# Other extra columns in the projections, attention weights in halves, and a reordered first and last slot, in a graph attention kernel

## What was changed

Projection block 0 has two further columns in all slots but the very first, and block 1 has none. The attention weights are made in two halves, and the context of a slot waits for each half. In the first slot the transposes of the adjacency and of the next input stand behind the splits of the projections. In the last slot the second linear half stands between the two score halves, one split of the values goes from VectorE to GpSimd, and the tail's context does its first half ahead of fewer warm-up transposes.

```diff
-    WARM_LAST = 18
+    WARM_LAST = 6
-    FURTHER = (((2, 4), (8, 12)), ((6, 10), (14, 16)), ((0, 0), (0, 0)))
+    FURTHER = (2, 0, 0)
...
-                            wide = S + further(s, c)
+                            wide = S + FURTHER[c]
...
             def context(s):
                 context_bank_free(s)
-                pe.wait_ge(p_lo_ready, s.done(NS, NS))
                 for i in range(NS):
                     for j in range(NS):
-                        context_part(s, i, j)
+                        if i == 0:
+                            pe.wait_ge(p_lo_ready, s.done(NS, j + 1))
+                        for a, b in PASSES:
...
                 linear(s, 0)
...
-                linear(s, 1)
-                scores(s, 0)
+                if is_last(s):
+                    scores(s, 0)
+                    linear(s, 1)
+                else:
+                    linear(s, 1)
+                    scores(s, 0)
                 scores(s, 1)
...
             def last():
+                context_bank_free(LAST)
+                pe.wait_ge(p_lo_ready, LAST.done(NS, 1))
+                for i in range(NS):
+                    for a, b in PASSES:
+                        context_pass(LAST, i, 0, a, b)
                 for _ in range(WARM_LAST):
                     nc.tensor.transpose(spare[:, 0:P], ident[:, :], ident[:, :])
-                context_bank_free(LAST)
-                for j in range(NS):
-                    pe.wait_ge(p_lo_ready, LAST.done(NS, j + 1))
-                    for i in range(NS):
-                        context_part(LAST, i, j)
+                pe.wait_ge(p_hi_ready, LAST.done(NS, NS))
+                for i in range(NS):
+                    context_pass(LAST, i, 1, "hi", "hi")
+                    context_pass(LAST, i, 1, "hi", "lo")
+                pe.wait_ge(p_lo_ready, LAST.done(NS, NS))
+                for i in range(NS):
+                    context_pass(LAST, i, 1, "lo", "hi").then_inc(ctx_done, 1)
...
             def weigh(s):
-                dve.wait_ge(exp_ready, s.done(NS, NS))
-                nc.vector.tensor_tensor(expd[:, :, :], expd[:, :, :], adj_t[:, s.stream],
-                                        ALU.mult).then_inc(weighed_ready, NS)
...
+                for j in range(NS):
+                    weigh_block(s, j)
+                    split_p_block(s, j)
...
             def last_slot(s):
...
                 add_bias(s, 0)
+                add_residual_late(prev, 0)
+                split_hl_late(s, 0)
+                mask_scores(s, 0)
+                add_residual_late(prev, 1)
+                weigh_block(s, 0)
                 add_bias(s, 1)
-                add_residual_late(prev)
-                mask_scores(s, 0)
-                split_hl_late(s, 0)
-                split_hl_late(s, 1)
+                split_p_block(s, 0)
...
             def slot(s):
...
                 split_g(s, 0)
                 if is_first(s):
                     split_lin(0, range(NH))
-                if exists(nxt):
+                if not is_first(s):
                     transpose_h(nxt)
+                split_g(s, 1)
                 if is_first(s):
-                    transpose_adj(s)
-                split_g(s, 1)
+                    transpose_h(nxt)
...
                 split_g(s, 2)
+                if is_first(s):
+                    transpose_adj(s)
```

More of the change, by code:

```diff
@@ L412, in turned @@
                 return h[:, s.half].rearrange("p k s -> p (k s)")
-            def further(s, c):
-                return FURTHER[c][s.layer][s.half]
             def project(s, c):
@@ L477, in context_bank_free, with context_pass @@
                     pe.wait_ge(normed_ready if before.layer == 0 else centred_ready, before.done_layer(NS, NS))
[L479 to L486, removed]
             def context(s):
                 context_bank_free(s)
-                pe.wait_ge(p_lo_ready, s.done(NS, NS))
                 for i in range(NS):
                     for j in range(NS):
-                        context_part(s, i, j)
+                        if i == 0:
+                            pe.wait_ge(p_lo_ready, s.done(NS, j + 1))
+                        for a, b in PASSES:
+                            wide = HL if b == "hi" else H
+                            last = nc.tensor.matmul(ctx_ps[:, i, 0:wide], pt[a][:, j, i * P:(i + 1) * P],
+                                                    hl[b][:, j, 0:wide],
+                                                    start=(j == 0 and a == b), stop=(j == NS - 1 and b == "lo"))
+                    last.then_inc(ctx_done, 1)
+            def context_pass(s, i, j, a, b):
+                wide = HL if b == "hi" else H
+                return nc.tensor.matmul(ctx_ps[:, i, 0:wide], pt[a][:, j, i * P:(i + 1) * P], hl[b][:, j, 0:wide],
+                                        start=(j == 0 and a == b), stop=(j == NS - 1 and a == "lo"))
             def slot(s):
@@ L649, in last_slot @@
                 take_hl(s, 0)
-                take_hl(s, 1)
                 sum_block(before, 1)
                 exponent(s, 0)
+                take_hl(s, 1)
             def slot(s):
@@ L669, in slot @@
                     take_h(nxt)
-                if s.layer == 0:
+                if s.layer == 0 and not is_first(s):
                     copy_mask(s)
@@ L674, in slot @@
                 take_g(s, 2)
+                if is_first(s):
+                    copy_mask(s)
                 if s.first_quad and 1 <= s.phase <= NH:
@@ L881, in scale_last, with add_residual_late @@
                                                    ALU.add).then_inc(affine_ready, 1)
-            def add_residual_late(s):
+            def add_residual_late(s, i):
+                yi = zy[:, s.stream, i, :]
                 dve.wait_ge(x_res_loaded[s.stream], s.done_own(16, 16))
[L886 to L890, removed]
+                dve.wait_ge(affine_ready, s.done_layer(NS, i + 1))
+                nc.vector.scalar_tensor_tensor(yi, yi, 0.0, x_res[:, s.stream, i, :], ALU.max,
+                                               ALU.add).then_inc(resid_ready, 1)
             def last_slot(s):
@@ L966, in last @@
                 prev, before = LAST.shift(-1), LAST.shift(-2)
-                weigh_block(LAST, 0)
                 mask_scores(LAST, 1)
-                split_p_block(LAST, 0)
                 weigh_block(LAST, 1)
@@ L979, in last @@
                 out_scalars(prev)
-                add_residual_late(LAST)
+                for i in range(NS):
+                    add_residual_late(LAST, i)
                 measure(LAST)
@@ L1044, in slot @@
                 if is_last(s):
-                    return
+                    return split_hl(s, 1)
                 if outputs(before):
```

## What the kernel has to compute

```python
for l in range(2):
    m_left  = einsum('bsh,oh->bso', h, W_left[l])
    m_right = einsum('bsh,oh->bso', h, W_right[l])
    u_left  = einsum('bih,bjh->bij', h, m_left) / sqrt(H)
    u_right = einsum('bih,bjh->bij', h, m_right) / sqrt(H)
    u = u_left * adj_tri + u_left * diag_mask + u_right * swapaxes(adj_tri, 1, 2)
    e = exp(u) * adj
    attention = e / (e.sum(2, keepdims=True) + 1e-10)
    h_lin = einsum('bsh,oh->bso', h, W_lin[l]) + b_lin[l]
    h = relu(layer_norm(attention @ h_lin, ln_a[l], ln_b[l]))
out = layernorm(x + h)
```

## Where the time went without the edit

| What | Value |
|---|---|
| Median of 3 runs | 960.74 us (960.24 to 962.73) |
| Profiled execution | 961.21 us, its span in the trace 959.5 us |
| Busy share PE, DVE, ACT, POOL | 99%, 80%, 55%, 41% |
| Share of PE in the chain that ended last | 97% |
| Granted clock of TensorE, mean | 0.996 |
| Weights on VectorE, 128x512: multiply, round, subtract | 693, 428, 692 ns |
| The same as 128x256 (last slot only) | 420, 290, 426 ns |
| A "lo" split of 128x384 on GpSimd | 1210 ns |
| Projection block 2 (18 matmuls), nearly every slot | 2.06 us |

### Its profile

The page is one execution under the profiler, slowest core; times in us unless marked ns, Lnnn a source line. Parts: engine busy times, 40 slices in busy tenths (PEclk is TensorE's granted clock), DMA queues, the critical chain, the costliest instruction groups (busy, mean ns, idle before and its releaser), DMA issues.

```text
span 959.5 us, 18762 instructions
## 1 busy us (share of the span) xinstructions
PE 945.8 (99%) x6589; PEld 943.6 (98%) x6589; DVE 765.4 (80%) x1689; ACT 523.8 (55%) x1089; POOL 392.2 (41%) x422
## 2 busy tenths in 40 slices
PE   8999999999999999999999999999999999999995
PEld 8999999999999999999999999999999999999995
DVE  5887887778977788767897688877888778986787
ACT  4555655555546455455554565554655555554554
POOL 2223464235632355323563245622555315552252
PEclk9999999999999999999999999999999999999998
DMA  8743245233451334523444324533255332462101
GB/s 179 193 112 72 67 101 131 51 72 72 105 132 42 72 72 110 133 51 55 97 95 124 67 40 105 139 71 67 39 108 144 79 61 51 99 155 67 39 18 49
DMA packets 305453, 84.85 MB, mean 88 GB/s; under 512 B 268240, under 2 KB 305360, under 8 KB 305360
## 3 DMA queue, kind: packets, MB, share of 16 engines
q1 hardware_dynamic: 304016, 82.87, 38.3%
q10 hardware_dynamic: 1344, 0.79, 0.3%
HBM read 58.46 MB, written 25.17 MB: 87 GB/s over the span
## 4 chain that ended last, share of the span: by engine, by line
PE 97%; SPq 1%; DVE 1%; issue 0%; DMA 0%; POOL 0%; POOLq 0%; ACT 0%; DVEq 0%
PE proj L445 41%; PE proj L456 21%; PE score L467 21%; PE ctx_ps L482 14%; SPq L301 1%; DMA adj_tiles<-in_adj 0%; SPq L323 0%; SPq L346 0%; DVE stats L814 0%; POOL out_inv L1000 0%; DVE masked L777 0%; PE spare L407 0%; SPq L328 0%; DVE zy L825 0%; POOLq L85 0%
## 5 line engine op out<-in xcount | busy, mean ns | idle before, releaser
L581 ACT CAST g_hi<-proj 128x512 fp32r<-128x512 f32 x192 | 112.8, 588 | 157.4 <-PE proj L445 157.2
L1005 POOL TENSOR_TENSOR hl_lo<-hl_full,hl_hi 128x384 fp32r<-128x384 f32 x126 | 151.0, 1210 | 95.1 <-ACT hl_hi L586 95.1
L445 PE MATMUL proj<-ht_hi,wr_hi 128*128 128x256 f32 (+4 forms) x576 | 161.1, 280 | 0.0
L445 PE MATMUL proj<-ht_hi,wr_lo 128*128 128x256 f32 x576 | 160.5, 279 | 0.0
L445 PE MATMUL proj<-ht_lo,wr_hi 128*128 128x256 f32 x576 | 160.4, 279 | 0.0
L445 PE MATMUL proj<-ht_lo,wl_hi 128*128 128x256 f32 x576 | 159.8, 278 | 0.0
L445 PE MATMUL proj<-ht_hi,wl_lo 128*128 128x256 f32 x576 | 159.7, 278 | 0.0
L445 PE MATMUL proj<-ht_hi,wl_hi 128*128 128x256 f32 x576 | 159.7, 278 | 0.0
L762 DVE TENSOR_TENSOR g_lo<-proj,g_hi 128x512 fp32r<-128x512 f32 x192 | 129.1, 672 | 13.3 <-ACT g_hi L581 11.9
L456 PE MATMUL proj<-wt_hi,ht_hi 128*128 128x384 f32 x384 | 128.9, 336 | 1.3 <-DVE g_lo L762 1.3
L467 PE MATMUL score<-g_lo,ht_hi 128*128 128x384 f32 x384 | 129.3, 337 | 0.0
(11 more groups left out here) (107 smaller groups left out, 2324.8 us busy)
## 6 DMA issues: line engine op xcount, KB each, us to landing
x_res<-in_x SPq DMA_DIRECT2D x32, 384.0 KB, 3.9
z_rows<-zy SPq DMA_DIRECT2D x32, 384.0 KB, 2.4
tiles<-z_rows SPq DMA_DIRECT2D x128, 96.0 KB, 3.0
tiles<-in_x SPq DMA_DIRECT2D x124, 96.0 KB, 3.1
out<-zy SPq DMA_DIRECT2D x31, 384.0 KB, 2.9
adj_tiles<-in_adj SPq DMA_DIRECT2D x128, 64.0 KB, 2.6
adj_stage<-in_adj SPq DMA_DIRECT2D x32, 256.0 KB, 3.1
w_stage<-in_L_gnn_W_lin SPq DMA_DIRECT2D x2, 576.0 KB, 6.2
```

Source lines behind the costliest of these rows:

```text
L445: last = nc.tensor.matmul(proj[c][:, at:at + wide], w[a][:, s.layer, k, c, :], turned(ht[b], s)[:, k * S:k * S + wide], start=(step == 0), ...
L581: nc.scalar.copy(g["hi"][:, c, :], proj[c][:, :]).then_inc(g_hi_ready, 1)
L1005: nc.gpsimd.tensor_tensor(hl["lo"][:, i, 0:H], hl_full[:, i, :], hl["hi"][:, i, 0:H].bitcast(F32), ALU.subtract).then_inc(hl_lo_ready, 1)
```

## Measured

The edit saved 0.76% of the run time.

The changed kernel takes 953.74 us (median of 4 runs, 953.55 to 954.42) against 960.98 us for the kernel before in the same runs: a ratio of 0.9924, interval 0.991 to 0.9937, or 7.2 us. The forecast was 954.1 us. The span of the profiled execution went from 959.5 to 951.9 us.

A forecast was written before the change was run, and what follows sets the result against it. TensorE was taken to bound the kernel. 960.7 - 5.0 (columns) - 1.3 (start) - 0.9 (tail), with 0 for the halves, gave 953.5 us; the likeliest time was put at 954.1 us, range 952.6 to 959.6 us.

The forecast's parts named there:

- largest term: Projection blocks 0 and 1: with 2 and 0 further columns every slot takes 4.11 us, 5.0 us less in all.
- two smaller ones: Attention weights in two halves, expected to change nothing (0), and half the last context matmuls moved earlier, about 0.9 us less.
- a sign that the slot is not the cause: Projection block 2, without further columns, ran in 2.06 us in nearly every slot whatever its layer and half.
- The losing case: Projection widths fitted to each slot type: 2 and 0 leave all at 4.25 us or more, about 962.5 us; slower chance 0.08.
- The halves: Attention weights: VectorE work in two halves costs it 0.46 us more per slot, yet PE should not wait: 0.
- The start: First slot: a split moved ahead of the adjacency transpose and its DMA ends PE's long wait, 1.3 us less.
- The tail: Behind the last scores: half of twelve context matmuls move ahead of the wait for the second mask, about 0.9 us less.

## Afterwards

### Why the prediction was right, and where it was wrong

The forecast was 954.1 us, 0.4 us above the 953.74 us measured. Its largest term was right in size and, in the main, in reason; two smaller ones missed by more than a microsecond each, and that they cancelled is luck.

**The main cause is the width of the first matmul of each projection block.** The step read that the 36 matmuls of projection blocks 0 and 1 took 4.11, 4.20, 4.19 or 4.25 us by slot type, put this down to the further columns and not to the slot, and expected 4.11 us everywhere, 5.0 us less. The trace after has 4.10 or 4.11 us in 62 of 63 slots. With the old widths put back into the changed kernel it took 959.04 us instead of 953.74 us: 5.3 us of the 7.2 us. With the width of block 0 at 256 instead of 258 columns it took 962.06 us, 4.24 us per stage. So 2 further columns in front of 36 matmuls save 0.13 us a slot. Most of what the change gained over the kernel before is in block 1, though, which lost its further columns: started with 10 or 14 it took 2.12 us, even behind a fast block 0, and started with none it takes 2.04 us. By block the gain is about 4 us in block 1 and 1 us in block 0.

One part of that step was weaker than it looked. It took projection block 2, fast with no further columns in nearly every slot, as a sign that the slot is not the cause. Block 2 follows the context, where blocks 0 and 1 follow the scores, and behind the scores a start without further columns led to the slow pace for all 36 matmuls. The forecast held because the new pair keeps the 2 columns of the fastest slot type. The losing case that it named, every slot at 4.25 us and the kernel at about 962.5 us, is nearly what the width of 256 gave.

Of the pace itself, the Trainium skill, TensorE: Matmul & The Clock Gate, section Back-to-back issue gap, gives N / 2.4 + 2.5 ns for the isolated gap of a warm matmul, by which, as an estimate, a 256-column one would come every 109 ns. Here the starts are 113 or 118 ns apart and the mean granted clock is 0.996 in both kernels, so the measurement decides, and the clock is not the difference.

**The halves: the step said 0, they gave 1.45 us.** The attention weights are made in two halves. The step read from the list of waits that PE never waits for the attention weights, and from durations that these were ready with time to spare. They were not. In 8 of the 15 slots of the fastest type before, the context began 0.14 or 0.15 us behind the end of the weights, as at 480.26 us behind 480.11 us, and took up to 2.27 us instead of 2.11 us. The halves cost VectorE 0.46 us more per slot, as forecast, but the first of them fills a wait of 0.55 us for the exponent, so the weights end 3.6 us into the slot instead of 3.9 us. That was worth more with the new widths, since every slot now comes to the context as early as only the fastest did: with the widths alone the kernel took 958.40 us against 961.39 us, its context stages grew from 134.4 to 136.2 us in sum (23 of the 63 were long) and projection block 2 by 0.7 us. In the changed kernel the context stages sum to 132.9 us. So the 5 us of the widths came only together with the halves, which the forecast held to be without effect. No run had the halves alone; their share is read from these stages. The Trainium skill, VectorE: DVE Perf Modes, section on the TRN2 errata, states (N + 151) / 0.96 ns for an fp32 two-tensor operation, 691 ns for 512 elements and, as an estimate by it, 424 ns for 256. The traces agree, with 692 and 420 to 426 ns: a cut in two costs one more fixed part.

**The start: the step said 1.3 us, it gave 1.24 us.** It moved a split of the projections ahead of the adjacency's transpose, and so of a DMA. The split was the one long wait, and it is gone; the kernel is 1.45 us ahead at the second slot's projections and 1.24 us at the third's. This is read from the two traces; no run had it alone.

**The tail: the step said 0.9 us less, it became 0.34 us longer.** It moved half of the last context's twelve matmuls ahead of the wait for the second score half, and counted the mask of that half from the end of the scores, as if VectorE were free. The context did start sooner, 9.99 us behind the start of the last projection block 2 against 10.54 us before. But from its first matmul to the norm it took 2.90 us against 1.88 us, so the norm starts 0.47 us later: the six warm-up transposes now stand between the halves (0.58 us), and the norm's first operation waits for the eleventh matmul instead of the ninth (0.35 us). And the context could have started sooner still: VectorE is busy from 932.36 to 936.95 us with two residuals, a split, a mask, a bias and the weights of the first half, so the mask of the second starts 0.8 us behind the last score matmul, much as before. The first residual took 1.28 us instead of 0.55 us beside a GpSimd addition, and the values' second half, now split on GpSimd, kept the context waiting for 1.6 us. With the bias of that half moved ahead the split came 0.8 us sooner, and the kernel took 953.89 us, the same: VectorE's rounding of the first half of the weights, 0.97 us instead of 0.29 us beside the split, held the context as long. Fewer warm-up transposes, or a further order of VectorE's queue, were not tried.

The two misses, 1.45 us for and 1.24 us against, are why the sum of 953.5 us is so close.

What stays open is why a matmul of the same shape has two paces, and why 2 columns lead to the fast one. The traces show that the pace depends on the first matmul of each block, that it can change over to the fast one after some matmuls and that it is handed on to a next block that starts without further columns. They also show the fast pace with no further columns at all where the second matmul started 0.07 us late, and the slow pace in 13 projection blocks 2 behind a context stage that had been held up. So timing at the start of a stage seems to matter, and the width may act through it; that is not shown.

### What to carry to other kernels

Where TensorE is the bound and its list of waits is empty, compare the time of the same stage from slot to slot: differences of 2 to 3.4% with equal matmuls are a pace that a small change of the first matmul can set, and it has to be measured for each place, since none, 2, 4 and 12 further columns gave 4.24, 4.10, 4.12 and 4.24 us here. Each block of matmuls has its own start: here two slot types had a fast first block and a slow second one. When a stage becomes faster, look at what arrives just in time behind it: a cut of VectorE's work in two cost 0.46 us a slot of a side engine and kept the gain, of which 2.5 of 5.4 us was lost without it. For a tail, write down the whole queue of the side engine between two events, not only the operation that ends it, and what stands in TensorE's own queue between the halves.

### What the hardware showed that I had not expected

- The same 256-column matmul runs at 0.113 or at 0.118 to 0.12 us from start to start, at an unchanged granted clock (0.996 in mean). A first matmul of 258 columns against one of 256 moves 36 matmuls from 4.24 to 4.10 us.
- A wait that is over almost as TensorE reaches it leaves no entry in the list of waits, yet costs 0.1 to 0.17 us when TensorE starts 0.14 or 0.15 us behind the operation it needs: the first context matmul then lasts 0.41 us instead of 0.34 us, and stages of 2.21 to 2.28 us stand for 2.11 us.
- VectorE operations stretch beside GpSimd: a residual of 0.55 us took 1.28 us beside a GpSimd addition, a rounding of 0.29 us took 0.97 us during a GpSimd split from 936.11 to 937.14 us. The Trainium skill, SBUF — State Buffer, section SBUF: two separate sides, says of the port pair that both engines share that, where VectorE's operation has two SBUF inputs or runs in a two-port mode, the one which starts first has the pair for the whole instruction and the other fully blocks. The second case agrees: VectorE's operation ended 0.15 us after the split.
